# Two tiles and two loads for the adjacency and its transpose, and new orders on all engines in a two-layer graph kernel

**Profiler page.** How to read it: one execution, slowest core, us unless ns; L and a number is a source line. 1 busy time by engine, 2 the same in 40 slices (tenths; PEclk the granted TensorE clock), 3 DMA queues, 4 the chain that set the end, 5 groups by cost and what they waited for, 6 DMA issues and landing times. The chain is left out here.

```text
span 628.4 us, 16449 instructions
## 1 busy us (share of the span) xinstructions
PE 614.3 (98%) x4034; PEld 567.2 (90%) x4034; DVE 537.3 (86%) x2120; ACT 520.5 (83%) x1221; POOL 305.2 (49%) x718
## 2 busy tenths in 40 slices
PE   8899999999999999999999999999999999999995
PEld 7799999999999999999999999999999999999874
DVE  4788998988888888898898888898898898898874
ACT  4888888888888888888888888888888888888662
POOL 3665455454554554554554544455455445544230
PEclk9999999999999999999999999999999999999999
DMA  6224343333333334334334333334334334333211
GB/s 192 85 53 103 85 113 101 86 111 100 92 103 109 85 101 109 84 101 109 84 101 109 84 100 109 93 92 109 95 89 109 101 84 110 101 84 94 70 41 52
DMA packets 114469, 60.19 MB, mean 96 GB/s; under 512 B 56015, under 2 KB 114446, under 8 KB 114446
## 3 DMA queue, kind: packets, MB, share of 16 engines
q1 hardware_dynamic: 114446, 59.93, 36.0%
HBM read 42.87 MB, written 16.84 MB: 95 GB/s over the span
## 5 line engine op out<-in xcount | busy, mean ns | idle before, releaser
L1060 PE MATMUL DD<-w_hi,h_hi 128*128 128x512 f32 x256 | 107.4, 420 | 0.4 <-DVE hb L864 0.2
L1060 PE MATMUL DD<-w_lo,h_hi 128*128 128x512 f32 x256 | 100.5, 392 | 0.0
L436 POOL TENSOR_TENSOR p_lo<-p2s,p_hi 128x512 fp32r<-128x512 f32 x64 | 76.8, 1200 | 47.0 <-ACT p_hi L595 47.0
L1060 PE MATMUL A<-w_hi,h_hi 128*128 128x384 f32 x256 | 91.6, 358 | 0.0
L1060 PE MATMUL A<-w_lo,h_hi 128*128 128x384 f32 x256 | 86.1, 336 | 0.0
L1064 PE MATMUL DD<-w_hi,h_lo 128*128 128x512 f32 x256 | 79.3, 391 | 0.0
L1073 PE MATMUL T<-ident,xn 128*128 128x128 f32 x512 | 77.2, 273 | 0.7 <-ACT xn L530 0.7
L404 POOL TENSOR_TENSOR var<-mv,eps_c 128x2 f32<-128x2 f32 x64 | 12.8, 200 | 133.2 <-DVE mv L779 133.2
L1060 PE MATMUL CC<-w_hi,h_hi 128*128 128x258 f32 x256 | 72.4, 304 | 0.6 <-DVE h_lo L791 0.6
L521 ACT ACTIVATE xn<-xs,nmr,rstd 128x256 f32<-128x256 f32 x128 | 69.7, 594 | 1.3 <-POOL nmr L397 1.3
L530 ACT ACTIVATE xn<-x1s,nmr,rstd 128x256 f32<-128x256 f32 x128 | 69.5, 590 | 1.5 <-POOL nmr L415 1.5
(11 more groups left out here) (116 smaller groups left out, 1913.1 us busy)
## 6 DMA issues: line engine op xcount, KB each, us to landing
xs<-x_dram SPq DMA_DIRECT2D x64, 256.0 KB, 2.9
adjs<-adj_dram SPq DMA_DIRECT2D x64, 256.0 KB, 2.7
out_dram<-ys SPq DMA_DIRECT2D x64, 256.0 KB, 2.2
sj<-sj_dram SPq DMA_DIRECT2D x60, 128.0 KB, 3.1
sj_row<-p2s SPq DMA_DIRECT2D x120, 0.5 KB, 2.4
wrow<-wcol SPq DMA_DIRECT2D x118, 0.5 KB, 2.0
wsm<-wprob SPq DMA_DIRECT2D x118, 0.5 KB, 2.0
sj_dram<-sj_row SPq DMA_DIRECT2D x60, 1.0 KB
```

The source lines that it names most:

```text
L436: pool.tensor_tensor(out=p2_lo[:, r], in0=p2s[:, r, :, 0:D], in1=p2_hi[:, r].bitcast(F32), op=ALU.subtract).then_inc(p2_lo_ready, 1)
L1060: nc.tensor.matmul(out_, h_hi[:, c, g], w[:, c], start=(c == 0 and n == 0), stop=False)
```

**Old kernel.**

| | before |
|---|---|
| time, median of 3 | 631.07 us |
| profiled execution: its own time, its span | 630.25 us, 628.4 us |
| busy share: PE, PEld, DVE, ACT, POOL | 98%, 90%, 86%, 83%, 49% |
| granted TensorE clock | 0.999 |
| PE busy, 0 to 15 us | 12.42 us |
| PE busy, 15 to 30 us | 12.87 us |
| PE busy, 30 to 50 us | 19.77 us |
| PE busy, 605 to 620 us | 13.10 us |
| PE's waits in 590 to 628.4 us for VectorE's u_lo | 3.2 us in 3 |
| adjs<-adj_dram | 64 loads, 256.0 KB each, 2.7 us to landing |
| DMA over the span | 96 GB/s, 114469 packets |

**Computes.**

```python
h = maximum(layernorm(x), 0)                       # layer 0
q, k = split(h @ W_qk.T);  v = h @ W_v.T
w = softmax_over_nodes(sum((q @ k.T) / 8 * adj, axis=-1))
x = x + w * v
h = maximum(layernorm(x), 0)                       # layer 1
Xw = h @ Wv + bv;  sj = Xw @ aw[:d];  si = Xw @ aw[d:]
alpha = adj * exp(leaky_relu(sj[None, :] + si[:, None] + ab, 0.2))
T = alpha / (sum(alpha, -1) + 1e-12)
H = h @ Wk[0] + T @ (h @ Wk[1]) + T @ T @ (h @ Wk[2]) + sum(bk)
x = x + maximum(H, 0)
```

**Patch.** The adjacency and its transpose get a tile and a load each. The slot of the transpose comes free after `adjacency_k` of four pairs before, and its load is issued one step ahead; that of the other is issued one step later than before. The orders of the calls change on all engines; the list of TensorE's calls and the computation stay the same.

```diff
-    adj_pairs = adj2.rearrange("(p g) n t m -> p n g (t m)", g=G)
+    adjt_pairs, adj_pairs = (adj2[:, :, t].rearrange("(p g) n m -> p n g m", g=G) for t in range(2))
...
-        adjs = sb("adjs", [P, RING, G, 2 * N])
+        adjts, adjs = sb("adjts", [P, RING, G, N]), sb("adjs", [P, RING, G, N])
...
+            def load_adjt(p):
+                if p.exists(-RING):
+                    sp.wait_ge(adjk_done, p.done(-RING))
+                sp.dma_start(adjts[:, p.slot()], adjt_pairs[p.index]).then_inc(adjt_in[p.slot()], 16)
...
             def step(p):                      # SyncE
-                load_adj(p)
+                load_adjt(p.at(1))
                 row_to_dram(p.at(-3))
                 softmax_to_columns(p.at(-1))
+                load_adj(p.at(-1))
...
             def step(p):                      # GpSimd
-                split_p2(p.at(-3))
+                split_p2(p.at(-4))
                 normalise0(p.at(2))
...
             def step(p):                      # ScalarE
                 split_u(p.at(-5))
-                split_p2(p.at(-3))
                 softmax_exp(p.at(-1))
                 norm_x1(p.at(-2))
                 save_qkv(p)
                 split_h1(p.at(-2))
                 transition(p.at(-4))
+                split_p2(p.at(-3))
...
             def step(p):                      # VectorE
-                edge_weights(p.at(-4))
-                score_bias(p.at(-1))
                 split_u(p.at(-5))
                 softmax(p.at(-1))
+                edge_weights(p.at(-4))
                 statistics0(p.at(2))
                 add_bias(p.at(-5), 0)
+                row_norm(p.at(-4))
                 moments0(p.at(2))
-                row_norm(p.at(-4))
                 add_bias(p.at(-5), 1)
                 split_h1(p.at(-2))
+                scores(p)
                 make_y(p.at(-5))
-                scores(p)
                 make_x1(p.at(-1))
                 split_transition(p.at(-4))
                 statistics1(p.at(-1))
                 moments1(p.at(-1))
                 split_h0(p.at(1))
+                score_bias(p)
                 edge_max(p.at(-3))
...
             def fill(p):                      # TensorE
-                fold_constants()
+                fold_logit_weights()
                 transpose_xn0(p[0])
-                fold_logit_weights()
                 qkv_hi(p[0], 0)
...
+                transpose_xn0(p[3])
+                adjacency_k(p[2])
+                fold_constants()
+                scores_to_rows(p[2])
                 transpose_xn1(p[0])
-                adjacency_k(p[2])
-                transpose_xn0(p[3])
-                scores_to_rows(p[2])
...
             def step(p):                      # TensorE
                 qkv_hi(p, 0)
                 qkv_lo(p, 0)
+                qkv_second(p)
                 transpose_xn0(p.at(1))
-                qkv_second(p)
                 first_hop(p.at(-5), 0)
+                transpose_xn1(p.at(-2))
                 first_hop(p.at(-5), 1)
-                transpose_xn1(p.at(-2))
+                adjacency_k(p)
                 first_weights(p.at(-4), 0)
-                adjacency_k(p)
                 transpose_transition(p.at(-4))
                 third_weight(p.at(-2))
                 first_weights(p.at(-4), 1)
...
             def drain(p):                     # TensorE
...
                 third_weight(p[5])
+                adjacency_k(p[7])
                 transpose_transition(p[3])
                 first_weights(p[3], 1)
                 second_hop(p[3])
-                adjacency_k(p[7])
                 scores_to_rows(p[7])
```

More of the change, by code:

```diff
@@ L190, in build @@
         x_in = [sem(f"x_in{r}") for r in range(RING)]
+        adjt_in = [sem(f"adjt_in{r}") for r in range(RING)]
         adj_in = [sem(f"adj_in{r}") for r in range(RING)]
@@ L311, in fill @@
                 load_x(p[0])
+                load_w0_v()
                 load_w0_qk()
-                load_w0_v()
                 load_fold()
                 load_x(p[1])
+                load_w2()
+                load_adjt(p[0])
+                load_adj(p[0])
                 load_x(p[2])
+                load_adjt(p[1])
                 load_x(p[3])
-                load_w2()
-                load_adj(p[0])
+                load_adjt(p[2])
                 load_w01()
+                load_x(p[4])
+                load_x(p[5])
                 load_adj(p[1])
-                load_x(p[4])
                 load_adj(p[2])
-                load_x(p[5])
+                load_adjt(p[3])
                 load_x(p[6])
+                load_adjt(p[4])
+                scores_to_rows(p[4])
+                load_x(p[7])
+                logits_to_row(p[2])
+                load_adjt(p[5])
                 load_adj(p[3])
[L327 to L330, removed]
             def step(p):
-                load_adj(p)
+                load_adjt(p.at(1))
                 row_to_dram(p.at(-3))
                 softmax_to_columns(p.at(-1))
+                load_adj(p.at(-1))
                 dram_to_all(p.at(-3))
@@ L343, in drain @@
             def drain(p):
-                load_adj(p[6])
+                load_adjt(p[7])
                 row_to_dram(p[3])
+                load_adj(p[5])
                 softmax_to_columns(p[5])
                 dram_to_all(p[3])
+                store_y(p[1])
                 scores_to_rows(p[6])
+                load_adj(p[6])
                 logits_to_row(p[4])
                 row_to_dram(p[4])
-                store_y(p[1])
                 softmax_to_columns(p[6])
                 dram_to_all(p[4])
-                load_adj(p[7])
+                logits_to_row(p[5])
                 store_y(p[2])
-                logits_to_row(p[5])
                 row_to_dram(p[5])
@@ L360, in drain @@
                 store_y(p[4])
+                load_adj(p[7])
                 store_y(p[5])
@@ L458, in fill @@
                 normalise0(p[3])
-                normalise1(p[0])
                 split_w2()
                 split_logit_weights()
+                split_w01(0)
+                normalise1(p[0])
+                normalise1(p[1])
                 normalise0(p[4])
-                normalise1(p[1])
+                split_w01(1)
                 logit_bias(p[0])
-                split_w01(0)
                 normalise1(p[2])
@@ L481, in drain @@
             def drain(p):
+                logit_bias(p[3])
+                split_p2(p[2])
                 split_p2(p[3])
-                logit_bias(p[3])
                 normalise1(p[5])
@@ L616, in fill @@
                 save_qkv(p[0])
+                split_w2()
                 split_h0(p[1])
-                split_w2()
-                split_w01()
[L620 to L624, removed]
+                norm_x(p[2])
+                softmax_exp(p[0])
+                save_qkv(p[1])
+                split_h0(p[2])
+                split_logit_weights()
+                split_w01()
+                softmax_exp(p[1])
                 norm_x(p[3])
-                softmax_exp(p[1])
+                save_qkv(p[2])
+                split_h0(p[3])
                 norm_x1(p[0])
-                save_qkv(p[2])
                 split_h1(p[0])
-                split_h0(p[3])
                 softmax_exp(p[2])
+                norm_x1(p[1])
+                save_qkv(p[3])
+                split_h1(p[1])
                 norm_x(p[4])
                 save_p2(p[0])
-                norm_x1(p[1])
+                split_p2(p[0])
                 exps(p[0])
-                split_h1(p[1])
-                split_p2(p[0])
-                save_qkv(p[3])
+                softmax_exp(p[3])
+                split_p2(p[1])
+                split_h0(p[4])
+                save_p2(p[1])
                 norm_x1(p[2])
-                split_h0(p[4])
+                exps(p[1])
+                split_h1(p[2])
+                save_qkv(p[4])
                 transition(p[0])
[L642 to L648, removed]
                 norm_x(p[5])
                 split_transition(p[0])
+                save_p2(p[2])
                 split_h0(p[5])
@@ L668, in drain @@
             def drain(p):
-                split_p2(p[3])
[L670 to L674, removed]
+                split_u(p[1])
+                softmax_exp(p[5])
+                norm_x1(p[4])
+                save_qkv(p[6])
+                split_h1(p[4])
+                split_p2(p[3])
+                transition(p[2])
                 split_h0(p[7])
-                transition(p[2])
                 save_p2(p[4])
@@ L679, in drain @@
                 exps(p[3])
+                split_u(p[2])
                 softmax_exp(p[6])
-                split_u(p[2])
                 norm_x1(p[5])
@@ L684, in drain @@
                 split_p2(p[4])
+                transition(p[3])
                 save_qkv(p[7])
-                transition(p[3])
                 save_p2(p[5])
@@ L690, in drain @@
                 split_u(p[3])
```

(125 more changed lines are left out.)

18 lines of the change are left out of this document (6 added, 12 removed).

**Forecast.** The prediction took TensorE to bound the kernel where the change acts. 631.1 us plus 5.1 us for the added passage, less 1.8 us from the ends, gave 634.4 us, between 629.5 and 637.5 us.

**After the run.** The edit saved 0.62% of the run time.

The changed kernel takes 627.46 us (median of 4 runs, 626.97 to 627.56) beside 631.09 us for the kernel before: a ratio of 0.9938, 95% interval 0.992 to 0.9956. It is faster by 3.6 us, where the prediction had it slower by 3.3 us.

A forecast was written before the change was run, and what follows sets the result against it.

The forecast's parts named there:

- The loop has no wait that a new order or an earlier transpose load could remove: TensorE from 60 to 590 us: busy for 529.66 of 530.00 us, so no removable wait in the loop.
- each passage from transposes to weight products costs 0.09 us: TensorE's loop: switching from identity transposes to weight matmuls, four times a step instead of three, about 5.1 us over 57 steps.
- the loads touch no wait of the loop: Loop's loads: twice as many adjacency packets of half the size, and the transposed half loaded sooner, touch no wait.
- the ends give 1.8 us back: Fill and drain, with TensorE's short waits and idle time: 1.0 us back in the fill, 0.8 us in the drain.
- The way to the other side: Loop's fourth passage hides behind a weight load paid anyway, ends return most idle time: 628.5 us; chance of faster 0.19.

**Why the prediction was wrong.**

The main cause of the measured gain: before the change TensorE waited in every step for VectorE's hb, the copy out of the PSUM bank that first_weights overwrites. The weight load came 0.053 us behind the end of hb in common steps and 0.124 us in the first step of a turn of the loop, and the wait took 0.11 us a step on average, with one step in four 0.23 us longer. With the change the load stands 0.32 to 0.44 us behind hb, the step falls from 9.363 to 9.282 us, and 48 steps give 3.85 us. A kernel with the new steps of all engines and the old fills and drains measured 626.8 us beside 630.3 us, the whole gain.

- **"The loop has no wait that a new order or an earlier transpose load could remove"**: this is the step that failed. It rested on 529.66 us busy of 530.00 us. The busy time is made of modelled ends that overlap the next start, so waits of 0.1 us vanish in it. The number of matmuls shows them: 3507 in that window before, 3535 after, at the same busy time. The Trainium skill, "Perfetto Trace Analysis", section "Tensor Engine Instruction (MATMUL, LD_WEIGHTS)", says that the start in a profile is the start of the data prefetch and that the end is estimated from the size, not observed; this trace agrees, with durations of 0.28 us for matmuls that start 0.12 us apart.
- **That each passage from transposes to weight products costs 0.09 us, of which the change has one more, 5.1 us in all**: there is a cost, but smaller and not where it was read. The matmul behind four transposes does hold its successor 0.08 us longer, but it starts 0.08 us too early by its record: four transposes before a hop take 0.36 us, before the adjacency product 0.43 us. The sum of both distances is the same. What the change parted is the adjacency product and the transition's transposes: by the same kind of sum, with the first product behind them counted in, they took 0.67 us apart and 0.62 us together, so 0.05 us a step instead of 0.09 us. With one passage fewer, the transposes of xn1 put back behind the first hop, the changed kernel measured 624.3 us instead of 627.5 us. That is near the 4 us that such a price asks for, yet in its trace the stretch with the moved transposes gave 0.01 us of the 0.05 us a step, and matmuls spaced closer in the qkv product and the second hop gave the rest. Why they stood closer is open.
- **That the loads touch no wait of the loop**: true of the load's own time, and misleading. With the old single load the changed orders took 727.2 us, with TensorE idle 1.4 us a step before the adjacency product.
- **That the ends give 1.8 us back**: the drain gave 0.7 us of the 0.8 us foretold; the fill, from which 1.0 us was expected, lost 1.8 us.
- **The way to the other side** was named with 628.5 us, near the measured time, but by a passage that hides and ends that pay. The ends paid nothing, the loop paid all.

Balance of a step: 0.11 us of wait gone, 0.05 us more for the adjacency product, some 0.02 us less in many small distances, which makes 0.08 us.

That the wait belongs to a ring of dependences and not to a short distance is read from the trace, and what did not help agrees. In the kernel before the ring is TensorE from first_weights over the adjacency product to the end of the second hop, then on ScalarE the copy of the hop's result (u_hi) and the high part of the next hop's input (p_hi), then GpSimd's low part (p_lo), then on VectorE the softmax weights (wprob), the statistics and hb, and again first_weights. wprob ended 0.08 us behind p_lo in every step, though it needs nothing of it, and took 0.44 us instead of the 0.27 us that it takes where p_lo runs at another time; the hold is seen in the traces, and no run took p_lo away. Moving the first hop 0.44 us earlier, which is not in the ring, changed nothing (630.3 beside 630.4 us). The Trainium skill, "TensorE: Matmul & The Clock Gate", section "Architectural detail: the array is 16× 32×32, not 1× 128×128", calls the queues of ScalarE and VectorE strictly first in, first out; the runs agree, since a hop 0.44 us earlier left hb where it was. Moving the adjacency product alone ahead of first_weights set TensorE waiting for the load (653.9 us); with the early load too, hb ended 0.5 us ahead of first_weights, but TensorE waited for the saved qkv (634.1 us). With TensorE's whole new step and p_hi moved on ScalarE as well, VectorE's old order held ScalarE up by 1.5 us a step (683.5 us). The new orders of all engines but with TensorE's old step took 660.6 us. Only the orders of the change together gave slack at all of these places. How much of it is owed to the adjacency product leaving the ring, and how much to p_hi and VectorE's order, was not taken apart.

**What to carry to other kernels.**

An engine that shows 99.9% busy may still wait a little in every step: count its instructions per window, and look whether its next weight load stands a constant few tens of nanoseconds behind the end of another engine's instruction. When it does, follow the ring of dependences back to the same instruction a step earlier, and change what lies in the ring; the one move outside it did nothing here. An instruction that takes longer than its like elsewhere can be a link: look what ends just before it on another engine. An order that fits the orders of four other engines is not to be judged by one move at a time: five partial versions here took 4 to 96 us more than the kernel before, one changed nothing, and the whole gained 3.6 us.

**What the runs showed of the hardware.**

- A matmul behind fp32 transposes starts, by its record, 0.03 us after the last transpose, where the transposes stand 0.109 us apart; the 0.08 us come back in the next distance. Single distances between starts of different kinds are not costs; sums over both sides are.
- In the first step of a turn of the loop the work that one engine hands to another starts later: the copy of qkv 0.115 us behind the last qkv matmul's recorded end instead of 0.037 us (changed kernel), GpSimd's p_lo 0.163 us behind p_hi instead of 0.078 us and a weight load 0.124 us behind the hb it waits for instead of 0.053 us (kernel before). Three such links in the kernel before made its first step of a turn 0.23 us longer; in the changed kernel the slack behind hb shrank there from 0.44 us to 0.32 to 0.39 us, and the step was no longer than the others.
- An instruction of VectorE can be held by one of GpSimd. In eight kernels, those before and after the change among them, the 2x128 wprob ended 0.07 to 0.08 us behind GpSimd's 128x512 p_lo (1.2 us) wherever the two overlapped, and took 0.33 to 1.23 us; it took 0.27 us in the two kernels in which they did not. In the kernel in which p_lo ran beside alpha, alpha took 1.02 to 1.21 us instead of 0.28 us.
- The spacing of the same matmuls differed between kernels in which nothing near them had changed: twelve of the qkv product took 2.080 us in one kernel and 2.109 us in another, at a granted clock of 1.00 in both. The cause stays open.
